# A Mamba-2 block with a low-rank gated feed-forward: the prologue reordered, B and C projected first, two groups of low-rank and transpose work moved

## The chip, the cores and the metric

The kernel runs on one core of one Trainium2 chip. The metric is the device time of one execution in microseconds (us). Engines: PE is TensorE, DVE is VectorE, ACT is ScalarE, POOL is GpSimd, SP is SyncE, which issues the DMAs here.

## The reference

Input x is 2 x 512 x 512 (batch, tokens, channels), all in fp32. Two sublayers in a row, each with a layer norm ahead of it and one behind it, then the residual:

```python
# sublayer 1: Mamba-2, 128 heads of 64, 8 groups with state 128, chunks of 128 tokens
proj = h @ in_proj_w.T                       # gate 8192 | x 8192, B 1024, C 1024 | dt 128
xBC  = silu(causal_conv4(xBC) + conv_b)
dt   = clip(softplus(dt + dt_bias), 0.001, 100);  A = -(1..128)
cs   = cumsum(dt * A) in a chunk
Y    = ((C B^T) * exp(cs_l - cs_s)) @ (x * dt)        # inside a chunk
     + exp(cs) * (C @ state)                          # from earlier chunks
     + x * D
state = state * exp(cs_last) + B^T @ (exp(cs_last - cs) * x * dt)
out  = (group_rms_norm(Y * silu(gate)) * norm_w) @ out_proj_w.T
# sublayer 2: hidden 1376, low-rank parts of rank 16, scaled by 2
lin(v, w, a, b) = v @ w.T + 2 * (v @ a.T) @ b.T
out  = lin(silu(lin(h, w1, A1, B1)) * lin(h, w3, A3, B3), w2, A2, B2)
```

## The kernel before

**Products.** Every large product is made of three fp32r matmuls: high x high, low x high, high x low (products3, line 1205). The high part of a weight slice is a cast on ACT (high, line 564), the low part a subtraction on POOL (low, line 434; DVE for output slices, line 830). Slices of 128 x 512 come by DMA on SP into four buffers raw, in the order of the list STREAM (line 80); the slices for projections, gates and up products have four buffers sw_h and sw_l, in the order of RING (line 97). SP issues a load only when the slice four places earlier has been split.

**Units.** The mixer runs in 16 units, one for each group and batch, in a pipeline over t: in step (t, c) with c from 0 to 3, unit u = t is projected and convolved, unit v = t - 1 is scanned in chunk c, and unit w = t - 2 is gated and projected out. X_AT (line 36) says which of the ten blocks of a unit (x blocks 0 to 7, B is 8, C is 9) are projected in which c, G_AT which gates, O_AT which output chunks. A projection (project, line 1222) is 12 matmuls into one of three banks; ACT makes the first tap of the convolution (first_tap, line 606) and casts the slice four places on, DVE makes the other three taps (taps, line 817), ACT the silu (conv_silu, line 624). At c = 0 PE first makes the Gram matrix of B and C (line 1228), turns B (line 1235), waits for the silu of x block 7 (line 1308) and turns x (line 1241). ACT also makes the decay matrices of the next chunk: four times four clamps (line 637), then exp (decays, line 648). Each engine's order is written out by hand.

**Prologue.** For both batches: layer norm (DVE statistics, POOL scale, DVE normalise, line 1045), PE transposes and their split (token_high, token_low), dt products (step_products, line 1348), dt and clip (step_sizes, softplus, step_clip, lines 1021, 729, 1030), cumulative sums (step_sums, keep_cumulative, lines 1359, 1039), their exps (keep_sums, line 742) and the transposes for them (step_turns, line 1369). SP stores the results to DRAM (store_sets, line 357) and reads them back for each chunk and group (load_sets, load_decays). Unit 0 is projected in between. The dt weight is the third slice in the stream.

**Middle and tail.** In the last step (t = 17) DVE also makes the norm and residual of batch 0 (tail0, tail1, lines 1094, 1101); PE turns its tokens ("mid", 0) between c = 1 and c = 2 (line 1405). The feed-forward takes, for each batch, the low-rank inputs (lora_low on PE, low_high on ACT, low_low on DVE: lines 1409, 773, 1114) and then 11 hidden tiles: up (line 1416), hidden, and down (line 1425) for the tile before. After the last tile come the low-rank output and the final norm of the batch on DVE (final, line 1131). A batch's lora_low comes after the final norm of the batch before in DVE's order. Bank order of the ring of three is written in xp_order (line 212).

## Time and profile before

| | |
|---|---|
| time, median of 3 runs | 1993.54 us (1991.92 to 2000.77) |
| the profiled execution | 2002.64 us, its span 2000.9 us |
| busy, share of the span | PE 92%, PE weight loads 74%, DVE 72%, ACT 65%, POOL 42% |
| mean granted clock of TensorE | 0.976 of full speed |
| the chain that ended last | PE 53%, ACT 17%, DVE 16%, issue 8%, DMA 3%, POOL 2% |
| HBM | 215.88 MB read, 5.24 MB written, 111 GB/s |

Busy is the time in which an engine has an instruction under way. The chain that ended last is followed back from the last instruction, at each step to what released it. The profile also lists every instruction in order of time; a row's bracket says how long its engine had been idle and what ended that.

### The profile page before, as it was taken

What the parts mean: (1) busy time and instruction counts of PE and PEld (TensorE: products, weight loads), DVE (VectorE), ACT (ScalarE), POOL (GpSimd) and SP (SyncE); (2) the same over time, 40 slices, a digit from 0 to 9 for tenths busy, and PEclk for the clock granted to TensorE, in tenths of its full rate; (3) what the DMA queues carried; (4) which work ended last, traced back from release to release, by engine and by line L of the source; (5) the groups of instructions that cost most, each with busy time, mean ns of one, the idle gap of its engine ahead of it and who ended that gap; (6) DMA issues with size and microseconds to landing.
All of it is one profiled execution on the core that took longest, in us unless ns stands there. A gap on an engine that the chain in (4) does not pass through costs nothing.

```text
span 2000.9 us, 27982 instructions
## 1 busy us (share of the span) xinstructions
PE 1836.9 (92%) x9936; PEld 1474.6 (74%) x9936; DVE 1433.6 (72%) x2124; ACT 1310.1 (65%) x2532; POOL 837.6 (42%) x632
## 2 busy tenths in 40 slices
PE   5578999999999999999999999999999988899797
PEld 4456777777777777777777777777778776677685
DVE  4378887888787878887888787878797877532312
ACT  4487777686767676877778687767677774333232
POOL 2022435343534444444435453444354433445353
PEclk9799999999999999999999999999999999899898
DMA  3243524252426242524252425242533342133332
GB/s 109 82 142 120 150 95 119 96 160 89 126 85 172 85 130 85 167 89 130 85 148 94 127 90 151 76 132 83 157 100 121 93 158 85 38 95 103 108 112 73
DMA packets 134250, 222.95 MB, mean 111 GB/s; under 512 B 11617, under 2 KB 65633, under 8 KB 125665
## 3 DMA queue, kind: packets, MB, share of 16 engines
q1 hardware_dynamic: 134112, 221.17, 36.1%
q8 instruction: 80, 1.31, 0.3%
q14 instruction: 58, 0.47, 0.1%
HBM read 215.88 MB, written 5.24 MB: 111 GB/s over the span
## 4 chain that ended last, share of the span: by engine, by line
PE 53%; ACT 17%; DVE 16%; issue 8%; DMA 3%; POOL 2%; SPq 0%; ACTq 0%; DVEq 0%; POOLq 0%
PE bank L1207 14%; PE bank L1209 13%; PE bank L1208 13%; ACT pm L645 4%; DVE ssum L920 3%; PE bank L1264 3%; DVE pm L872 3%; DVE x_ch L827 3%; DMA raw<-w_stream 3%; PE bank L1274 3%; ACT sw_h L573 2%; PE bank L1244 2%; PE bank L1258 1%; ACT L653 1%; ACT sg L673 1%
## 5 line engine op out<-in xcount | busy, mean ns | idle before, releaser
L441 POOL TENSOR_TENSOR sw_l<-raw,sw_h 128x512 fp32r<-128x512 f32 x334 | 463.5, 1394 | 830.7 <-ACT sw_h L573 830.3
L1207 PE MATMUL bank<-xT_h,sw_h 128*128 128x512 f32 x1336 | 549.2, 411 | 4.0 <-POOL sw_l L441 2.5
L1209 PE MATMUL bank<-xT_l,sw_h 128*128 128x512 f32 x1336 | 526.1, 394 | 0.0
L1208 PE MATMUL bank<-xT_h,sw_l 128*128 128x512 f32 x1336 | 525.7, 394 | 0.0
L827 DVE SCALAR_TENSOR_TENSOR x_ch<-bank,cpar,x_ch 128x511 f32<-128x511 f32 (+2 forms) x384 | 286.8, 747 | 68.4 <-ACT x_ch L621 59.3
L645 ACT ACTIVATE pm<-pm,gs 128x128 f32<-128x128 f32 x1024 | 321.4, 395 | 0.0
L1207 PEld LDWEIGHTS bank<-xT_h,sw_h 128*128 128x128 f32 x1336 | 255.0, 191 | 68.5 <-issue 16.7
L1208 PEld LDWEIGHTS bank<-xT_h,sw_l 128*128 128x128 f32 x1336 | 254.8, 191 | 56.6 <-issue 7.2
L1209 PEld LDWEIGHTS bank<-xT_l,sw_h 128*128 128x128 f32 x1336 | 253.9, 190 | 55.5
L479 POOL TENSOR_TENSOR yT_l<-x_ch,yT_h 128x512 fp32r<-128x512 f32 x128 | 188.6, 1493 | 152.3 <-ACT yT_h L666 152.3
L621 ACT ACTIVATE x_ch<-bank,cpar 128x512 f32<-128x512 f32 x128 | 99.6, 778 | 232.7 <-PE bank L1209 231.8
L1207 PE MATMUL bank<-wo_h,yT_h 128*128 128x512 f32 x600 | 241.4, 402 | 11.5 <-POOL yT_l L479 11.5
L1209 PE MATMUL bank<-wo_l,yT_h 128*128 128x512 f32 x600 | 235.0, 392 | 0.0
L1208 PE MATMUL bank<-wo_h,yT_l 128*128 128x512 f32 x600 | 234.8, 391 | 0.0
L914 DVE TENSOR_TENSOR x_ch<-x_ch,sg 128x512 f32<-128x512 f32 x128 | 117.5, 919 | 153.0 <-ACT sg L635 152.0
L573 ACT CAST sw_h<-raw 128x512 fp32r<-128x512 f32 x334 | 202.9, 614 | 23.8 <-DMA raw<-w_stream 19.0
L872 DVE TENSOR_TENSOR pm<-pm,cb 128x1024 f32<-128x1024 f32 x128 | 178.9, 1439 | 0.0
L1264 PE MATMUL bank<-pm,xdt 128*64 128x128 f32 x2048 | 142.5, 282 | 23.6 <-DVE pm L872 21.5
L1264 PEld LDWEIGHTS bank<-pm,xdt 128*64 128x64 f32 x2048 | 111.2, 138 | 47.2 <-issue 34.2
L1207 PEld LDWEIGHTS bank<-wo_h,yT_h 128*128 128x128 f32 x600 | 113.3, 189 | 39.5 <-issue 17.8
L1209 PEld LDWEIGHTS bank<-wo_l,yT_h 128*128 128x128 f32 x600 | 113.2, 189 | 24.7
L1208 PEld LDWEIGHTS bank<-wo_h,yT_l 128*128 128x128 f32 x600 | 113.5, 189 | 21.7
(116 smaller groups left out, 2572.4 us busy)
## 6 DMA issues: line engine op xcount, KB each, us to landing
raw<-w_stream SPq DMA_DIRECT2D x352, 256.0 KB, 3.8
pm<-css SPq DMA_DIRECT2D x64, 1024.0 KB, 4.8
ebc<-ecs SPq DMA_DIRECT2D x96, 256.0 KB, 4.6
raw<-f_stream SPq DMA_DIRECT2D x92, 256.0 KB, 2.8
acc<-x_in SPq DMA_DIRECT2D x8, 256.0 KB, 5.1
gsd<-acc SPq DMA_DIRECT2D x2, 1024.0 KB, 4.4
gs<-gsd SPq DMA_DIRECT2D x16, 128.0 KB, 3.4
x_ch<-x_in SPq DMA_DIRECT2D x8, 256.0 KB, 4.5
```

The costliest lines, as they stand in the source:

```text
L441: pool.tensor_tensor(sw_l[:, d, :], src, sw_h[:, d, :].bitcast(fp32), ALU.subtract).then_inc(s_lo, 1)
L479: pool.tensor_tensor(yT_l[:, d, :, :], x_ch[:, w % 3, 4 * h:4 * h + 4, tok(c)], yT_h[:, d, :, :].bitcast(fp32), ALU.subtract).then_inc(s_y ...
L573: act.copy(sw_h[:, SLOT[what], :], src).then_inc(s_hi, 1)
L621: act.activation(conv_of(u, k), xp_bank(("x", u, k))[:], ACT.Identity, bias=cpar[:, d, 5 * k + 4:5 * k + 5], scale=cpar[:, d, 5 * k + 3:5 ...
L645: last = act.activation(pm[:, d, h, :], pm[:, d, h, :], ACT.Relu, bias=gs[:, u % 2, R_CS + c, h:h + 1], scale=-1.0)
L827: dve.scalar_tensor_tensor(dst[:, sh:], src[:, 0:SEQ - sh], cpar[:, d, w:w + 1], dst[:, sh:], op0=ALU.mult, op1=ALU.add).then_inc(s_tap, 1)
L872: dve.tensor_tensor(part, part, cb[:, c:c + 1, :].to_broadcast([P, HH, CHUNK]), ALU.mult).then_inc(s_pm, 1)
L914: dve.tensor_tensor(dst, dst, sg[:, k % 2, :], ALU.mult).then_inc(s_yg, 1)
L1207: pe.matmul(to, lh, rh, start=first, stop=False)
L1208: pe.matmul(to, ll, rh, start=False, stop=False)
L1209: return pe.matmul(to, lh, rl, start=False, stop=last)
L1264: mm = pe.matmul(YD[j * HD:(j + 1) * HD, tok(n // 2)], xdt[:, head * HD:(head + 1) * HD], pm[:, pair(u, c) % 2, head, :], start=True, stop ...
```

## The change

The order of the ten blocks becomes B, C, 0, 1 ... 7 in all units, and the tables of counts follow it. In the prologue the dt slice comes first; POOL makes the input norm's scale ahead of any subtraction and that of batch 1 right after the first four slices; PE makes the dt products of batch 0 ahead of any projection; ACT and DVE get orders of their own in place of the pattern by c. PE's wait for block 7 at c = 0 becomes one for each half of the x transposes. The transposes of the mid norm of batch 0 move from ahead of c = 2 of the last step to ahead of c = 3, with DVE's add_out of one chunk pulled ahead of them. The low-rank inputs of batch 1 (slice A, product, both splits) move ahead of the last down product of batch 0 and its final norm. No instruction of arithmetic is added or taken away.

```diff
@@ line 33 @@
-X_AT = [[0, 1, 2], [3, 4, 5], [6, 7], [BLK_B, BLK_C]]
+X_AT = [[BLK_B, BLK_C, 0], [1, 2, 3], [4, 5], [6, 7]]
+X_ORDER = [k for ks in X_AT for k in ks]
@@ line 83 @@
             if t == 0 and c == 0:
-                every.insert(2, ("dt", 0, 0))
+                every.insert(0, ("dt", 0, 0))
     for b in range(BATCH):
-        every.append(("A", b, 0))
+        if b == 0:
+            every.append(("A", b, 0))
...
             every += [("w1", b, o), ("w3", b, o), ("aux", b, o), ("w2", b, o)]
+        if b + 1 < BATCH:
+            every.append(("A", b + 1, 0))
@@ line 178 @@
-        blocks = table((u, k) for u in range(NU) for k in range(NBLK))
+        blocks = table((u, k) for u in range(NU) for k in X_ORDER)
@@ line 188 @@
         s_red, s_rs, s_acc = sem("s_red"), sem("s_rs"), sem("s_acc")
-        n_tap = table((u, k, i) for u in range(NU) for k in range(NBLK) for i in range(TAPS - 1))
+        n_tap = table((u, k, i) for u in range(NU) for k in X_ORDER for i in range(TAPS - 1))
@@ line 214 @@
                 for c in range(NC):
-                    if (t, c) == (LAST, 2):
+                    if (t, c) == (LAST, 3):
@@ line 372 @@
             load_params(1)
-            while cursor[0] <= PLACE["x", 0, NBLK - 1]:
+            while cursor[0] <= PLACE["x", 0, X_ORDER[-1]]:
@@ line 456 @@
                     row = wo_h[96:128, B2S, :]
-                    pool.wait_ge(s_lo, n_lo["w2", a, OT - 1])
+                    pool.wait_ge(s_lo, n_lo["w2", a, OT - 1] if a + 1 == BATCH else n_lo["A", a + 1, 0])
@@ line 526 @@
             pool.wait_ge(s_half, 1)
-            for s in RING[:2]:
-                advance(s)
...
             advance(RING[SW - 1])
+            norm_scale(("in", 1))
...
                 step(0, c)
-                if c == 1:
-                    norm_scale(("in", 1))
@@ line 606 @@
                 act.wait_ge(s_use, n_use["x", u, k])
+                if k == X_ORDER[0]:
+                    act.wait_ge(s_par[d], 16 * (group_of(u) // 2 + 1))
                 if k == 0:
-                    act.wait_ge(s_par[d], 16 * (group_of(u) // 2 + 1))
@@ line 749 @@
             T_BANKS = [3, 5, 6, 7]
-            advance(RING[1])
+            def tap_first(k):
+                first_tap(0, k)
+                advance(ahead_of(("x", 0, k)))
+            advance(RING[0])
...
             advance(RING[SW - 1])
-            for c in range(NC):
-                if c == 1:
-                    softplus(0)
-                    keep_dt(0)
-                if c == 2:
-                    keep_sums(0)
-                    for kt in range(KT):
-                        token_high(("in", 1), kt, bank[T_BANKS[kt]])
-                if c == 3:
-                    softplus(1)
-                    keep_dt(1)
-                    keep_sums(1)
-                step(0, c)
+            softplus(0)
+            tap_first(BLK_B)
+            keep_dt(0)
+            tap_first(BLK_C)
+            conv_silu(0, BLK_B)
+            tap_first(0)
+            keep_sums(0)
+            tap_first(1)
+            conv_silu(0, BLK_C)
+            conv_silu(0, 0)
+            for kt in range(KT):
+                token_high(("in", 1), kt, bank[T_BANKS[kt]])
+            tap_first(2)
+            conv_silu(0, 1)
+            tap_first(3)
+            conv_silu(0, 2)
+            tap_first(4)
+            softplus(1)
+            keep_dt(1)
+            clamped(0, 0, 0)
+            tap_first(5)
+            clamped(0, 0, 1)
+            tap_first(6)
+            clamped(0, 0, 2)
+            keep_sums(1)
+            clamped(0, 0, 3)
+            decays(0, 0)
+            conv_silu(0, 3)
+            conv_silu(0, 4)
+            tap_first(7)
+            conv_silu(0, 5)
+            conv_silu(0, 6)
+            conv_silu(0, 7)
@@ line 776 @@
             step(LAST, 1)
+            step(LAST, 2)
...
                 token_high(("mid", 0), kt, xp_bank(("T", 0, kt)))
-            step(LAST, 2)
@@ line 795 @@
                 advance(("w3", b, 0))
-                low_high(b)
+                if b == 0:
+                    low_high(b)
@@ line 807 @@
                 advance(("B2", b, 0))
+                if b + 1 < BATCH:
+                    low_high(b + 1)
@@ line 948 @@
                 ring = [s for s in step_slices(t, c) if s[0] != "out"]
-                if pending(t, c):
+                if pending(t, c) and (t, c) != (LAST, 3):
@@ line 1042 @@
-            def input_norm(b):
+            def input_stats(b):
...
                 stats(("in", b), lambda j: acc[:, b, j, :])
+            def input_norm(b):
...
+            input_stats(0)
...
                 token_low(("in", 0), kt, bank[T_BANKS[kt]])
+            step_sizes(0)
+            input_stats(1)
+            step_clip(0)
+            taps(0, BLK_B)
+            keep_cumulative(0)
+            taps(0, BLK_C)
+            input_norm(1)
...
             taps(0, 1)
-            step_sizes(0)
-            taps(0, 2)
-            step_clip(0)
-            taps(0, 3)
-            input_norm(1)
-            taps(0, 4)
-            keep_cumulative(0)
-            taps(0, 5)
...
                 token_low(("in", 1), kt, bank[T_BANKS[kt]])
+            taps(0, 2)
+            step_sizes(1)
+            taps(0, 3)
+            taps(0, 4)
+            step_clip(1)
+            taps(0, 5)
+            keep_cumulative(1)
             taps(0, 6)
-            step_sizes(1)
             taps(0, 7)
-            step_clip(1)
-            keep_cumulative(1)
-            taps(0, 8)
-            taps(0, 9)
@@ line 1106 @@
             step(LAST, 1, tail1)
+            step(LAST, 2)
+            add_out(NU - 1, O_AT[2][1])
...
                 token_low(("mid", 0), kt, xp_bank(("T", 0, kt)))
-            step(LAST, 2)
@@ line 1139 @@
+            low_low(0)
             for b in range(BATCH):
-                low_low(b)
@@ line 1156 @@
                             token_low(("mid", 1), kt, xp_bank(("T", 1, kt)))
+                if b + 1 < BATCH:
+                    low_low(b + 1)
@@ line 1240 @@
                 m_free(("xt", u, c, h))
+                if c == 0:
+                    pe.wait_ge(s_csl, n_csl[u, 4 * h + 3])
@@ line 1304 @@
                         turn_b(v)
-                    if c == 0:
-                        pe.wait_ge(s_csl, n_csl[v, CT - 1])
@@ line 1376 @@
             pe.wait_ge(s_trl, KT)
+            step_products(0)
+            project(0, BLK_B)
+            project(0, BLK_C)
             project(0, 0)
+            step_sums(0)
             project(0, 1)
-            step_products(0)
+            step_turns(0)
             project(0, 2)
-            project(0, 3)
-            project(0, 4)
-            step_sums(0)
-            project(0, 5)
-            step_turns(0)
-            project(0, 6)
...
                 turn_tokens(("in", 1), kt, bank[T_BANKS[kt]], lambda j: scratch(1, j))
-            project(0, 7)
+            project(0, 3)
...
             step_products(1)
-            project(0, 8)
+            project(0, 4)
+            project(0, 5)
             step_sums(1)
+            project(0, 6)
             step_turns(1)
-            project(0, 9)
+            project(0, 7)
...
             step(LAST, 1)
+            step(LAST, 2)
...
                 turn_tokens(("mid", 0), kt, xp_bank(("T", 0, kt)), xn_of(0))
+            step(LAST, 3)
...
                 channels(("A", b, 0), b).then_inc(s_use, 1)
-            step(LAST, 2)
-            step(LAST, 3)
@@ line 1440 @@
+            lora_low(0)
             for b in range(BATCH):
-                lora_low(b)
@@ line 1450 @@
                             turn_tokens(("mid", 1), kt, xp_bank(("T", 1, kt)), xn_of(1))
+                if b + 1 < BATCH:
+                    lora_low(b + 1)
```

## Rows read from the trace of the kernel before

**Rows 1.** Part 1 of the page: an engine's busy time, share of the span, instructions.

```profile
PE 1836.9 (92%) x9936; PEld 1474.6 (74%) x9936; DVE 1433.6 (72%) x2124; ACT 1310.1 (65%) x2532; POOL 837.6 (42%) x632
```

**Rows 2.** Busy time of each engine by stretch, with granted clock and DMA.

```profile
110.00:1770.00 1660.00, 1572.85 (x8776) 1260.23 (x8774) 1325.60 (x1941) 1182.05 (x2318) 710.99 (x497) 0.99 0.37 113
```

**Rows 3.** PE in order of time, prologue: start, time (us), line, operation, count [idle before].

```profile
20.02 0.80 PE L1207 MATMUL bank<-xT_h,sw_h 128*128 128x512 f32 x1 [1.40 <-DVE xT_l L1013]
...
24.35 0.40 PE L1207 MATMUL bank<-xT_h,sw_h 128*128 128x512 f32 x1
...
27.09 0.22 PE L1207 MATMUL bank<-wo_h,xT_h 128*128 128x128 f32 x1
...
32.40 0.45 PE L1207 MATMUL bank<-xT_h,sw_h 128*128 128x512 f32 x1
...
45.09 2.08 PE L1364 MATMUL bank<-cf,x_ch 128*128 128x128 f32 x8 [4.26 <-DVE x_ch L1037]
...
62.18 1.12 PE L1372 MATMUL bank<-cf,x_ch 128*128 128x128 f32 x4 [8.82 <-DVE x_ch L1041]
...
92.31 2.07 PE L1364 MATMUL bank<-cf,x_ch 128*128 128x128 f32 x8 [11.01 <-DVE x_ch L1037]
...
108.86 2.05 PE L1232 MATMUL bank<-c_ch,b_ch 128*128 128x128 f32 x8 [7.54 <-ACT c_ch L626]
...
112.55 0.47 PE L1207 MATMUL bank<-xT_h,sw_h 128*128 128x512 f32 x1
```

**Rows 4.** PE, ACT and DVE in order of time, middle.

```profile
1721.21 0.60 ACT L635 ACTIVATE sg<-bank 128x512 f32<-128x512 f32 x1 [2.13 <-DVE x_ch L914]
...
1724.48 0.69 DVE L914 TENSOR_TENSOR x_ch<-x_ch,sg 128x512 f32<-128x512 f32 x1
...
1724.71 3.65 PE L1345 MATMUL bank<-cf,x_ch 128*128 128x128 f32 x16 [6.94 <-DVE x_ch L1006]
...
1730.99 0.77 PE L1207 MATMUL bank<-wo_h,yT_h 128*128 128x512 f32 x1 [2.63 <-POOL yT_l L479]
```

**Rows 5.** PE in order of time, the start of batch 1 of the feed-forward.

```profile
1884.32 0.76 PE L1422 MATMUL bank<-wo_h 128*128 128x512 f32 x1 [8.39 <-DVE wo_h L1117]
...
1894.26 0.50 PE L1422 MATMUL bank<-wo_h 128*128 128x512 f32 x1 [0.96 <-POOL wo_h L456]
```

**Rows 6.** POOL in order of time, prologue.

```profile
9.08 2.48 POOL L441 TENSOR_TENSOR sw_l<-raw,sw_h 128x512 fp32r<-128x512 f32 x2 [8.26 <-ACT sw_h L573]
```

**Rows 7.** DVE in order of time, prologue.

```profile
12.92 1.91 DVE L1006 TENSOR_SCALAR x_ch<-acc,mv,lnr 128x512 f32<-128x512 f32 x4 [3.31 <-POOL lnr L498]
...
43.16 0.69 DVE L1033 SCALAR_TENSOR_TENSOR x_ch<-x_ch 128x512 f32<-128x512 f32 x1 [4.59 <-ACT x_ch L733]
...
59.21 2.32 DVE L827 SCALAR_TENSOR_TENSOR x_ch<-bank,cpar,x_ch 128x511 f32<-128x511 f32 x3
```

**Rows 8.** ACT in order of time, prologue.

```profile
39.25 1.28 ACT L731 ACT_TABLE_LOAD   x1
40.55 0.63 ACT L731 ACTIVATE x_ch<-x_ch 128x512 f32<-128x512 f32 x1
...
103.78 2.46 ACT L645 ACTIVATE pm<-pm,gs 128x128 f32<-128x128 f32 x8
```

**Rows 9.** Busy time by stretch, granted clock, after the wait of 4.26 us.

```profile
45.00:50.50 5.50, 5.41 (x13) 3.34 (x14) 4.79 (x11) 4.26 (x6) 2.50 (x2) 0.50 0.00 0
```

**Rows 10.** PE and ACT in order of time, boundaries of units.

```profile
181.37 1.13 PE L1232 MATMUL bank<-c_ch,b_ch 128*128 128x128 f32 x8 [1.52 <-ACT c_ch L626]
...
278.82 0.63 ACT L626 ACTIVATE c_ch<-c_ch 128x512 f32<-128x512 f32 x1
...
285.46 1.05 PE L1232 MATMUL bank<-c_ch,b_ch 128*128 128x128 f32 x8
```

**Rows 11.** The chain that ended last, in order of time: start, time (us), what.

```profile
68.83 4.42 DMA gsd<-acc
...
74.11 8.01 DMA raw<-w_stream
```

## The prediction, made before the changed kernel was run

> **What bounds the kernel now.** I read the busy shares of the page first: TensorE (PE) is busy for 1836.9 of 2000.9 us [rows 1]. Then the table by stretches: in the 1660 us between 110 and 1770 PE is busy for 1572.9 us at a granted clock of 0.99 of full speed [rows 2]. So the long middle is PE's own work, and there only fewer matmuls would help. Then the order in time of PE, for its idle time. The prologue has four waits in a row, each on the chain that makes the step sizes (dt, its clip, its cumulative sums) or on the convolution of C: 4.26, 8.82, 11.01 and 7.54 us, 31.6 us in all, before the first projection of the next unit at 112.55 [rows 3]. Two further waits stand outside the steady part: 6.94 us for the transposes of the mid norm [rows 4] and 8.39 us for the low-rank inputs of the second batch [rows 5]. The change aims at these six. What remains is to ask what is late next.
>
> **Part 1, the prologue.** Every step is worked with durations of before; times are those that I expect on the new clock face, unless a row of before is named.
> (a) POOL stops running two subtractions (2.48 us) ahead of the input norm's scale, which takes 1.35 us more until the normalise starts at 12.92 [rows 6, 7]. The statistics end at 9.6, so the scale is done at 11.0 and the normalise starts there, 1.9 us earlier. PE's transposes and their copies follow unchanged, so its first product starts at 18.2.
> (b) The dt products come first. They take 5.3 us (27.09 to 32.40 [rows 3]); the projection that they displace took 4.33 (20.02 to 24.35 [rows 3]), 1.6 over the next one, since the clock was still low, so I add 1.5: end 24.9. DVE's two step-size operations 1.4, ScalarE's exp, table, ln 2.6 (40.55 to 43.16, the first table load lying in its idle time), DVE's clip 1.9: dA stands at 31.3 [rows 7, 8]. PE projects B, C and block 0 meanwhile, 2.72 each (24.35 to 27.09 [rows 3]), until 33.1. The wait of 4.26 is gone, with 1.8 us of cover; the statistics of batch 1 (2.8 us on DVE) lie inside the softplus.
> (c) The sums. Before, they took 5.28 (92.31 to 97.6) at the low clock; with no idle time ahead of them I take half, 2.7: end 35.8. Projection 1 runs to 38.5. DVE does the taps of B (2.24 for three) to 33.6 and the copy of the sums to 34.95, so the transposes find their data: the wait of 8.82 is gone. ScalarE's exps and copy end at 39.8, projection 2 at 41.7, batch 1's transposes at 43.4, projection 3 at 46.1, the same time as DVE's low halves. Second dt products 46.2 to 51.5, projection 4 to 54.2, projection 5 to 56.9.
> (d) **What is late next: ScalarE.** Its order puts first_tap(4) ahead of softplus(1), and that waits for projection 4, though dt is ready at 53.2. Tap and cast 1.3 (to 55.75), table, exp, table, ln 3.9, clip 1.9: dA at 61.6, and PE, done at 56.9, waits 4.7. The sums then run at the low clock (as before after the wait of 4.26, when it was 0.50 [rows 3, 9]): 5.3, to 66.9; projection 6 to 69.7, projection 7 to 73.
> (e) ScalarE from 59.6: copy 0.6, eight clamps 2.4 (1.2 per four [rows 8]), two tap-and-cast pairs 2.6, the second of them only after projection 6, so at 71.2; clamps 1.2, table 1.3, three exps and a copy 2.1: 75.9. Clamps 1.2, decays 2.0, table 1.3, two silus 1.1, tap and cast 1.3, DVE's taps of block 7 to 84.4, last silu 85.0. PE stands from 73.0 but for the Gram matrix and B's transposes (1.5), and projects B of the next unit at 85.4. Before, that unit's first projection was at 112.55: 27.1 us earlier. The clock takes 2.4 of it back: after some 9 us of idle PE its first 5.5 us run at 1.2 GHz in place of 2.4 (from 45 to 50.5, after the wait of 4.26, the granted clock was 0.50 [rows 9]), whereas at 112.55 it was up again. **Part 1 gives 24.7.** Bounds: 28 if the clock costs nothing and the handoffs are shorter; 19 if a weight slice is late (rival 1).
>
> The Trainium skill, "ScalarE: Activation LUTs", section "What ACT_TABLE_LOAD costs", adds a drain of 1.38 us to each load, 2.66 in all. The trace disagrees: the load at 39.25 takes 1.28, and the exp starts at 40.55 [rows 8]. By the page the four loads in (d) and (e) would give a gain of 19.2 for this part; I keep the row.
>
> **Part 2, B and C first in every unit.** No unit has more or fewer slices per chunk (3, 3, 2, 2), so each engine has the same work per step. What moves is what the Gram matrix waits for: C is done three chunks earlier, and the last silu (block 7 now) holds up only the second half of the x transposes. At one boundary there was a wait, 1.52 at 181.37 [rows 10]; Gram, B's transposes and the first x half (about 2 us) now cover it: **1.5**. At the others C's silu ended at 279.45 and Gram ran at 285.46 [rows 10]: 6 us of cover, nothing to win. The trace can't show the new order, so I bound it by that same 1.52 us, arising or vanishing at about one in four of the 14 other boundaries, plus or minus 5, and take 0, the value of the row with 6 us of cover.
>
> **Part 3, the mid transposes behind chunk 2.** Before: from the last gate (1717.6) PE waited 6.94, transposed 3.65, waited 2.63, and began the output projection at 1730.99 [rows 4]. Now it begins when y's halves exist: ScalarE's last gate silu starts at 1721.21, cast to 1722.3, POOL's scale until 1722.6, subtraction 1.25: 1723.9, 7 us earlier. The second half's gate product ends at 1725.17 [rows 4] and is in time. But the gap before it, 6.3 us, still lowers the clock, as the one of 6.94 did: out(0) takes 8.2 us (5.4 and 2.8 for the clock), square sums, out(1) to 1738.1. The transposes now stand there, with one extra wait each for add_out and for the first low half: to 1740.4. ScalarE's queue holds the next y cast behind the last transpose copy, and POOL subtracts it: 1743.0, a new wait of 2.6. out(2), sums, out(3) end at 1754.4, where they ended at 1757.4. That is 3.0, less about 0.8 for a dip of the clock after the new wait: **2.2**. Bounds 0.5 and 4.
>
> **Part 4, low-rank inputs of batch 1 before the last down projection.** The 8.39 [rows 5] came from DVE: it ran the final norm of batch 0 ahead of low_low(1). Now low_low(1) is first. Followed on: A's slice is cast only after the last hidden tile, so PE starts it 1.0 late; down and B2 follow with the same 1.4 wait as before; the first w1 runs at 1873.7. The final norm still occupies DVE, until 1883.8 by my count, no earlier than before, and hidden(1, 0) sits behind it: product, ScalarE's copy and the cast of aux, POOL's two subtractions, 3.1 us, so PE's low-rank matmul of tile 1 starts at 1886.9 after a new wait of 4.4. Before it started at 1894.26 [rows 5]: 7.4 earlier. The new wait lowers the clock as the 4.26 one did, for 5.5 us, 2.7: **4.7**. Bounds 3 and 7.4.
>
> **Sum.** 24.7 + 1.5 + 0 + 2.2 + 4.7 = 33.1 us. The profiled execution took 2002.64 (span 2000.9), so 1969.5 on its own terms. It lies 9.1 above the median 1993.54 (1991.92 to 2000.77), and I take the sum from the median, by which the result is measured: 1993.5 less 33.1, **1960.5** with rounding.
>
> **Rivals.**
> 1. A late weight slice (chance 0.15). After the store of the sets (4.42 us), the 1 MB decay load goes out ahead of the slices, and the first slice took 8.01 us on the chain that ended last [rows 11]. In the new order the slice is issued at 45.6, lands at 53.6 and is wanted at 55.1, with softplus(1) queued behind it. Only 1.5 us of cover; 8 us late costs 6.5: gain 26.5, 1967.
> 2. Parts 3 and 4 return nothing, since each leaves a wait (2.6 and 4.4) in place of the one removed (0.10): gain 26.2, 1967.
> 3. The prologue doesn't shorten as said, because ScalarE in program order is its bound throughout and the waits only change names (0.05): gain 10, 1983.
> 4. ScalarE stands still as long again as a table load takes (1.28 us) at each of the four loads in (d) and (e), which only the new order puts on the path (0.02): 5.1 less, gain 28, 1965. The page's drain is of that size.
> 5. Better: unit boundaries lose small waits I take for nothing (0.06): gain 45, 1948.
> 6. Slower (0.02). The second half of the x transposes now waits at every boundary for the silu of block 7. It comes 1.7 us after Gram's start, so the cover is 7.7 us; the loss begins where that silu ends more than 7.7 later than C's did, and eats the whole gain from 10.1 later (2.4 at each of 14 boundaries, 33 us). At 12 later: 14 times 4.3 is 60, less 33: 2021. For it speaks only that ScalarE's queue in chunk 3 is full; against it, that blocks 6 and 7 take exactly the places of B and C.
>
> **How the numbers follow.** Forecast 0.60, 1960.5; rivals as above. The range must leave out no more than 2 in 10: parts at their poor ends (19 + 0 - 5 + 0.5 + 3 = 17.5) give 1976, at their good ends (28 + 2 + 5 + 4 + 7.4) 1947; both at once are unlikely, so 1948 to 1974, which also holds rivals 1, 2, 4 and 5. A measurement of this kernel tells 0.5% (10 us) from no change: faster by more than that is all but rivals 3 (half) and 6, 0.95; within it 0.03; slower 0.02.
>
> **What would show it.** Right: no PE wait over 1 us between 18 and 56; then one of about 4.7 before the second sums and several before the first projection of unit 1 at about 85; a 1.5 us shorter boundary at t = 2; a wait of 2 to 3 before the third output projection; one of 4 to 5 before tile 1's low-rank matmul; starts of Gram in the steady part 100 and 104 us apart as before. Wrong: a cast waiting for DMA before softplus(1), steady units of another length, or a clock that stays up through the new waits.

## The result, and the profile after

The changed kernel took 1977.56 us (median of 5 runs, 1974.77 to 1986.66), the kernel before 1993.54 (5 runs, 1991.92 to 2000.86): ratio 0.9911, 95% interval 0.9882 to 0.9941. It is faster by 16.0 us, where the prediction said 33.1 and its range began at a gain of 19.5. The profiled execution took 1986.66 (span 1984.9), against a span of 2000.9 before, so the two traces can be compared: they differ by 16.0 as well.

| stretch, by PE's instructions | before | after | gain | forecast |
| --- | --- | --- | --- | --- |
| start to unit 1's first projection | 112.55 | 93.25 | 19.3 | 27.1 |
| to unit 2's first projection | 71.4 | 73.9 | -2.5 | -2.4 + 1.5 |
| to the last unit's Gram matrix (steady part) | 1428.8 | 1430.4 | -1.7 | 0 |
| to the tail's first low-rank product | 150.1 | 153.1 | -3.0 | 2.2 |
| to the end of the span | 238.0 | 234.2 | 3.9 | 4.7 |

Part 1 of the page and the table by stretches, of the kernel after, for [rows 1] and [rows 2]:

```profile
PE 1845.4 (93%) x9936; PEld 1482.0 (75%) x9936; DVE 1430.5 (72%) x2124; ACT 1300.6 (66%) x2528; POOL 837.2 (42%) x632
```
```profile
110.00:1770.00 1660.00, 1575.99 (x8740) 1263.11 (x8739) 1312.58 (x1930) 1168.28 (x2294) 711.97 (x501) 0.98 0.37 113
```

PE has the same 9936 matmuls and was busy 8.5 us longer for them, in a span 16 us shorter. So some 24 us of idle time went, and a third of that came back as more busy time for the same number of matmuls. PE in order of time shows where, against [rows 3]; columns as there:

```profile
14.61 3.65 PE L1381 MATMUL bank<-cf,x_ch 128*128 128x128 f32 x16 [14.61 <-DVE x_ch L1035]
19.65 0.47 PE L1243 MATMUL bank<-wo_h,xT_h 128*128 128x128 f32 x1 [1.40 <-DVE xT_l L1042]
19.93 0.41 PE L1244 MATMUL bank<-wo_h,xT_l 128*128 128x128 f32 x1
20.14 0.41 PE L1245 MATMUL bank<-wo_l,xT_h 128*128 128x128 f32 x1
...
29.95 0.73 PE L1243 MATMUL bank<-xT_h,sw_h 128*128 128x512 f32 x1
...
34.54 0.39 PE L1243 MATMUL bank<-xT_h,sw_h 128*128 128x512 f32 x1
...
68.84 2.08 PE L1400 MATMUL bank<-cf,x_ch 128*128 128x128 f32 x8 [4.46 <-DVE x_ch L1066]
...
83.24 1.16 PE L1268 MATMUL bank<-c_ch,b_ch 128*128 128x128 f32 x8 [2.71 <-ACT acc L751]
...
88.22 1.03 PE L1282 MATMUL bank<-cf,x_ch 128*128 128x128 f32 x4 [3.39 <-ACT x_ch L628]
92.52 1.08 PE L1282 MATMUL bank<-cf,x_ch 128*128 128x128 f32 x4 [3.25 <-ACT x_ch L628]
93.25 0.78 PE L1243 MATMUL bank<-xT_h,sw_h 128*128 128x512 f32 x1
```

Two of the four old waits are gone (4.26 and 8.82); those of 11.01 and 7.54 stand as 4.46 and as 2.71, 3.39 and 3.25. New is what stands between 19.65 and 34.54: the 48 short dt products start 0.21 us apart and last from 19.65 to 29.95, 10.3 us where they took 5.3 before, and projection B behind them takes 4.59 (to 34.54) in place of 2.72.

ScalarE in order of time, at the place where the prediction put "what is late next":

```profile
61.70 0.78 ACT L623 ACTIVATE x_ch<-bank,cpar 128x512 f32<-128x512 f32 x1 [5.57 <-PE bank L1245]
62.38 0.61 ACT L574 CAST sw_h<-raw 128x512 fp32r<-128x512 f32 x1
63.01 1.28 ACT L733 ACT_TABLE_LOAD   x1
64.30 0.63 ACT L733 ACTIVATE x_ch<-x_ch 128x512 f32<-128x512 f32 x1
```

It stood 5.57 us for projection 4, then ran tap, cast, table load and exp, in the order foretold. The weight slice of the cast was there. The load took 1.28 and the exp began 0.01 later.

DVE and POOL around the input norm, for [rows 6] and [rows 7]:

```profile
10.66 3.80 DVE L1035 TENSOR_SCALAR x_ch<-acc,mv,lnr 128x512 f32<-128x512 f32 x4 [1.57 <-POOL lnr L502]
...
10.60 1.26 POOL L447 TENSOR_TENSOR wo_l<-raw,wo_h 128x512 fp32r<-128x512 f32 x1
11.82 1.44 POOL L445 TENSOR_TENSOR sw_l<-raw,sw_h 128x512 fp32r<-128x512 f32 x1
```

The normalise starts 2.26 us earlier than before, and its four operations take 3.80 instead of 1.91. The two that run beside POOL's subtractions take 1.48 each, the two behind them 0.53 and 0.54.

The boundary at t = 2, for [rows 10]: Gram no longer waits, the second half of the x transposes does.

```profile
162.99 1.16 PE L1268 MATMUL bank<-c_ch,b_ch 128*128 128x128 f32 x8
...
166.78 0.66 PE L1282 MATMUL bank<-cf,x_ch 128*128 128x128 f32 x4 [1.76 <-DVE cb L878]
```

The middle, for [rows 4], with the granted clock over the start of the third output projection (the third figure from the end: 0.50):

```profile
1710.46 0.76 PE L1243 MATMUL bank<-wo_h,yT_h 128*128 128x512 f32 x1 [6.21 <-POOL yT_l L483]
...
1719.61 0.58 PE L1319 MATMUL bank<-cf,ssum 128*128 128x2 f32 x4 [0.59 <-DVE ssum L949]
...
1725.61 1.66 PE L1381 MATMUL bank<-cf,x_ch 128*128 128x128 f32 x12
...
1730.89 0.77 PE L1243 MATMUL bank<-wo_h,yT_h 128*128 128x512 f32 x1 [2.63 <-POOL yT_l L483]
```
```profile
1730.89:1736.50 5.61, 5.61 (x13) 4.43 (x14) 3.92 (x2) 1.79 (x5) 2.37 (x2) 0.50 0.01 3
```

The tail, for [rows 5]: PE, and what DVE does ahead of the hidden tile.

```profile
1862.21 1.19 PE L1494 MATMUL bank<-wo_h 128*128 128x512 f32 x4 [1.41 <-DVE wo_h L1197]
1876.74 0.64 PE L1457 MATMUL bank<-wo_h 128*128 128x512 f32 x1 [3.97 <-POOL wo_h L460]
...
1868.42 2.97 DVE L1170 TENSOR_SCALAR x_ch<-bank,mv,lnr 128x512 f32<-128x512 f32 x4 [2.08 <-POOL lnr L502]
1871.30 2.49 DVE L1174 TENSOR_TENSOR acc<-x_ch,acc 128x512 f32<-128x512 f32 x4
1873.71 0.68 DVE L1160 TENSOR_TENSOR sg<-bank,sg 128x512 f32<-128x512 f32 x1
```

### The profile page after: what moved, and what is told of

Same layout as the page of the kernel before. It is cut to its first block, busy times and chain, and to the rows that moved or that the text cites. A ratio compares the mean times of both kernels' runs of the same rounds, so it can differ in the third digit from the quotient of the medians.

```text
span 1984.9 us, 28007 instructions
## 1 busy us (share of the span) xinstructions
PE 1845.4 (93%) x9936; PEld 1482.0 (75%) x9936; DVE 1430.5 (72%) x2124; ACT 1300.6 (66%) x2528; POOL 837.2 (42%) x632
## 4 chain that ended last, share of the span: by engine, by line
PE 54%; ACT 17%; DVE 16%; issue 8%; DMA 2%; POOL 2%; SPq 0%; ACTq 0%; DVEq 0%; POOLq 0%
PE bank L1243 14%; PE bank L1245 14%; PE bank L1244 14%; ACT pm L647 4%; PE bank L1302 3%; DVE ssum L949 3%; DVE pm L901 3%; PE bank L1312 3%; DVE x_ch L856 2%; ACT sw_h L574 2%; DMA raw<-w_stream 2%; PE bank L1282 2%; ACT L655 1%; ACT sg L675 1%; PE bank L1296 1%
## 5 line engine op out<-in xcount | busy, mean ns | idle before, releaser
L445 POOL TENSOR_TENSOR sw_l<-raw,sw_h 128x512 fp32r<-128x512 f32 x334 | 458.8, 1380 | 817.0 <-ACT sw_h L574 816.7
L1243 PEld LDWEIGHTS bank<-xT_h,sw_h 128*128 128x128 f32 x1336 | 255.7, 191 | 68.5 <-issue 18.2
L1243 PE MATMUL bank<-wo_h,yT_h 128*128 128x512 f32 x600 | 242.9, 405 | 17.1 <-POOL yT_l L483 17.1
L1243 PEld LDWEIGHTS bank<-wo_h,yT_h 128*128 128x128 f32 x600 | 114.0, 190 | 45.7 <-issue 23.7
```

The source lines that it names most:

```text
L445: pool.tensor_tensor(sw_l[:, d, :], src, sw_h[:, d, :].bitcast(fp32), ALU.subtract).then_inc(s_lo, 1)
L1243: pe.matmul(to, lh, rh, start=first, stop=False)
```

## The experiments

Each edit is made on the changed kernel, but for the order alone. "Unit 1" below is the start of its first projection (93.25 after). Ratios are to the kernel before, with their 95% intervals; it was run again beside each group of experiments, at medians of 1996 to 2000 us, so totals are compared by the ratios and not by the microseconds. Each trace is of one execution. Four of them have the changed kernel's own prologue (the changed kernel, its repeat in number 10, and numbers 6 and 7, whose edits come later): their unit 1 starts at 93.25, 91.74, 92.76 and 90.49, 92.1 in the mean.

**1. Projection B ahead of the short products.** Is the loss in the prologue the place of the short products?

```diff
-            step_products(0)
             project(0, BLK_B)
+            step_products(0)
             project(0, BLK_C)
```

> The changed kernel with one line moved: PE projects block B ahead of the dt products of batch 0. Theory (the clock stays low while PE does only the 48 short 128-column products, and rises some 3 us after 512-column matmuls begin): projection B at the low clock, about 4.3 us, then the 48 products at 5.3 to 6 us in place of 10.3, so the products end at about 29.5 as now and projection B comes for nothing; unit 1's first projection starts about 5 us earlier than the 93.25 of the changed kernel, total down 5 us. Rival (the clock rises a fixed time after the start, whatever PE does; the 10.3 us are something else about these products): the products still take about 10, dt is ready 4.3 us later and the total goes up 0 to 4 us.

1976.39 us, ratio 0.9887 (0.9866 to 0.9909); unit 1 at 88.01. PE in order of time:

```profile
19.28 0.51 PE L1243 MATMUL bank<-xT_h,sw_h 128*128 128x512 f32 x1 [1.40 <-DVE xT_l L1042]
...
22.12 0.22 PE L1243 MATMUL bank<-wo_h,xT_h 128*128 128x128 f32 x1
...
27.42 0.45 PE L1243 MATMUL bank<-xT_h,sw_h 128*128 128x512 f32 x1
```

The same 60 matmuls take 8.1 us (2.84 and 5.30) in place of 14.9, and unit 1 starts 5.2 earlier. So the short products cost their 10.3 us by standing first, not by their number. Of the 5.2, 0.4 is a start of PE's transposes that was earlier by chance (14.24 for 14.61); against the mean of 92.1 unit 1 is 4.1 earlier. And one step of the expectation missed: projection B was to run at the low clock in 4.3 us, as it did first in the kernel before (4.33), and took 2.84, so here the clock was already up when it began. Why it was is not shown. In the total the gain over the changed kernel can't be told, as the intervals of 0.9887 and 0.9911 overlap.

**2. PE kept busy before the transposes.** Eleven (WARM) matmuls of 512 columns on a tile that POOL zeroes first, whose result nobody reads.

```diff
+            pe.wait_ge(s_heat, 1)
+            for _ in range(WARM):
+                pe.matmul(bank[0][:], heat[:, 0:P], heat[:], start=True, stop=True)
             pe.wait_ge(s_const, 16)
             for kt in range(KT):
                 turn_tokens(("in", 0), kt, ...)
```

> The changed kernel with 11 dummy matmuls (128x128 by 512 columns, fp32, of zeros) on PE from the start, while it waits for the input. Theory (low clock costs the prologue): the first transposes take 1.8 us in place of 3.65, the 48 dt products 5.3 in place of 10.3, projection B 2.7 in place of 4.6; the second dt clip and unit 1's first projection come 7 to 9 us earlier (93.25 to about 85), total down 7 to 9. Rival (the path does not run through PE's products): the stretch shortens but unit 1's first projection moves by under 2 us.

1977.46 us, ratio 0.9894 (0.9875 to 0.9913); unit 1 at 88.51. The transposes took 1.94 in place of 3.65 and the products began 0.11 us apart, but fell to 0.21 at 20.7. Their stretch in the table of busy times: PE busy throughout, granted clock 0.50.

```profile
20.80:26.00 5.20, 5.20 (x26) 5.20 (x25) 0.00 (x0) 0.00 (x0) 0.65 (x1) 0.50 0.43 124
```

The products took 8.1 us and projection B 4.93, where 5.3 and 2.7 were expected, and unit 1 came 4.7 earlier, not 7 to 9. What the edit bought for certain is the faster transposes. The quick start of the products is not shown to be its work: in number 10 and in experiment 7, without these matmuls, they also began 0.11 us apart, fell to 0.21 at 22.0 and 22.75, and took 8.74 and 7.86 us. In no execution did an early start at the high clock last through the short products when they stood first; that speaks for the order, not for a cold start alone.

**3. POOL's first subtractions held until the input norm is done.**

```diff
             norm_scale(("in", 0))
+            pool.wait_ge(s_xn, 1)
             advance(RING[SW - 1])
```

> The changed kernel with POOL's subtractions held until the first normalise is done (a wait on s_xn). Theory (DVE's four normalise operations took 3.80 us in place of 1.91 because POOL subtracts beside them): they take 1.9, PE's first transpose starts at 12.7 in place of 14.61, all of the prologue 1.9 earlier, unless the later low half of the dt weight is then what PE waits for (POOL then ends it at about 14, before the 17.7 at which it is needed). Rival (the slower normalise has another cause, such as the input's DMA still landing): still 3.8 us and no gain.

One run, 1976.63 us; unit 1 at 89.84. DVE and PE in order of time, and the table of busy times for PE's stretch:

```profile
10.90 1.91 DVE L1036 TENSOR_SCALAR x_ch<-acc,mv,lnr 128x512 f32<-128x512 f32 x4 [1.57 <-POOL lnr L502]
```
```profile
18.00 0.33 PE L1244 MATMUL bank<-wo_h,xT_h 128*128 128x128 f32 x1 [1.40 <-DVE xT_l L1043]
...
20.18 0.41 PE L1245 MATMUL bank<-wo_h,xT_l 128*128 128x128 f32 x1
20.39 0.42 PE L1246 MATMUL bank<-wo_l,xT_h 128*128 128x128 f32 x1
```
```profile
20.00:26.00 6.00, 6.00 (x32) 6.00 (x30) 0.00 (x0) 0.00 (x0) 1.58 (x2) 0.51 0.53 131
```

The normalise is back at 1.91 and PE's products start at 18.00, where step (a) had them at 18.2. Here too they began fast and fell, at 20.2, and took 8.36 us. Unit 1 is 3.4 us earlier. The part of it that comes from the shorter products is not shown to be POOL's doing, since number 10 has 8.74 us without the edit.

**4. ScalarE's softplus of batch 1 ahead of first_tap(4).**

```diff
-            tap_first(4)
             softplus(1)
+            tap_first(4)
```

(VectorE's clip of batch 1 goes ahead of the taps of block 4 with it.)

> The changed kernel with ScalarE's softplus(1) ahead of first_tap(4), and VectorE's clip of batch 1 ahead of the taps of block 4. Theory: the order on ScalarE made the wait of 4.46 us ahead of the second sums (ScalarE stood from 56.1 to 61.7 for projection 4 while the step sizes were ready at 60.3). The exp can start 2.7 us earlier: sums at 65.9 in place of 68.84, the wait 1.5, and the sums and the projection behind them less slow; the first projection of unit 1 3 to 4.5 us earlier (93.25 in the changed kernel). Rival: ScalarE's total work bounds the prologue, the tap and cast pushed back cost what the softplus wins, and unit 1 starts less than 1 us earlier.

1973.23 us, ratio 0.9858 (0.9841 to 0.9875); unit 1 at 86.48, 6.8 earlier, more than expected. PE:

```profile
64.91 1.16 PE L1400 MATMUL bank<-cf,x_ch 128*128 128x128 f32 x8 [0.49 <-DVE x_ch L1066]
```

The sums start 3.9 earlier after a wait of 0.49. Then they take 2.31 us to the next projection's start where they took 4.50 (68.84 to 73.34), and that projection 3.1 where it took 3.8. So of the 6.8, 2.9 is the clock that the wait of 4.46 had cost. Against the mean of 92.1 it is 5.6. The rival, that ScalarE's total work is the bound here, falls.

**5. The order of blocks alone, on the kernel before** (with the wait of the x transposes split by half, and the tables of counts that follow the order).

```diff
-X_AT = [[0, 1, 2], [3, 4, 5], [6, 7], [BLK_B, BLK_C]]
+X_AT = [[BLK_B, BLK_C, 0], [1, 2, 3], [4, 5], [6, 7]]
```

> The kernel before with the new block order alone (B, C, 0 to 7, and the wait of the x transposes split by half); prologue, middle and tail as before. Theory (the order is worth nothing in the steady part and saves only the wait for C's silu at the start of unit 1): the wait of 7.5 us at 108.9 goes or shrinks to some 4 us since blocks 6 and 7 now end the prologue; units from t = 3 on keep their lengths of 100 and 104 us; ratio 0.996 to 1.001. Rival (the new order costs in the steady part, the 3.4 us that the changed kernel lost between 184 and 1717): units get longer by 0.25 us each in the mean, total within 2 us of before or above it.

1998.05 us (10 runs), ratio 0.9993 (0.9981 to 1.0006). In the prologue the wait for C's silu becomes one for the last x block's:

```profile
106.90 1.09 PE L1248 MATMUL bank<-cf,x_ch 128*128 128x128 f32 x4 [5.81 <-ACT x_ch L628]
```

Unit 1 starts at 107.64 (112.55 before), unit 2 at 181.11 (183.99), and the steady part takes 1424.9 us (1428.8). Nothing of it can be told in the total: what part 2 gives or costs by itself is within the interval, 4 us of gain to 1 of loss, which holds the predicted 1.5 as well as nothing.

**6. The two ends undone.** Mid transposes back ahead of chunk 2, low-rank inputs of batch 1 back behind the last down projection.

```diff
             step(LAST, 1)
-            step(LAST, 2)
             for kt in range(KT):
                 turn_tokens(("mid", 0), kt, ...)
+            step(LAST, 2)
             step(LAST, 3)
@@
-                if b + 1 < BATCH:
-                    lora_low(b + 1)
                 down(b, OT - 1)
```

(and lora_low(b) back at the head of the batch; the other engines and the stream follow.)

> The changed kernel with the mid transposes put back ahead of chunk 2 of the last step and the second batch's low-rank inputs put back behind the first batch's last down projection; the prologue and the block order stay changed. Theory after the traces: the middle edit loses and the tail edit gains. From the first Gram matmul of the last unit to the first low-rank matmul of the tail the changed kernel takes 153.1 us and the kernel before 150.1; here 150 (3 shorter). From there to the last low-rank correction 220.4 and 224.3; here 224.3 (3.9 longer). Sum +0.9. Rival, the prediction's own terms: both edits gain (2.2 and 4.7), so the first stretch grows to 155.3 and the sum is 6.9 longer than the changed kernel.

1980.95 us, ratio 0.99 (0.9879 to 0.9921). Last Gram to the tail's first low-rank product 150.6 (153.1 after), from there to the last correction 224.3 (220.4 after). Both as the theory said, within 0.6. The tail edit gains 3.9. That the middle edit loses these two numbers don't show by themselves: the same stretch took 150.7 in number 10, with the edit in place, and part of the difference of 2.5 is the last unit's own way to its last gate (105.5 against 106.6). From the last gate on it is 45.1 against 46.5; number 10 takes that up. The kernel before's own row is back:

```profile
1703.64 3.65 PE L1372 MATMUL bank<-cf,x_ch 128*128 128x128 f32 x16 [6.93 <-DVE x_ch L1029]
```

**7. The two new waits taken away:** ScalarE casts y for the third output projection ahead of the transpose copies; VectorE's last additions of batch 0 go behind its next hidden tile.

```diff
             step(LAST, 2)
+            y_high(NU - 1, 2, 0)
+            y_high(NU - 1, 2, 1)
             for kt in range(KT):
                 token_high(("mid", 0), kt, ...)
@@
                     hidden(b, o)
+                    if b and o == 0:
+                        final_add(b - 1)
```

> The changed kernel with two edits in different stretches. Middle: ScalarE casts y's halves for the third output projection ahead of the mid transpose copies. Theory: the wait of 2.62 us before that projection goes, and with it the low clock in it (8.6 us in place of 5.4): the stretch from the last unit's Gram to the tail's first low-rank matmul goes from 153.1 to about 147.6. Rival: the transposes themselves or the earlier wait of 6.2 us keep the clock low, and only 2.6 come back (150.5). Tail: VectorE's final additions of batch 0 (2.4 us) move behind its first hidden tile of batch 1. Theory: the wait of 3.97 us before tile 1's low-rank matmul was VectorE's final norm, so 2.4 us of it go, up to 4 with the clock (220.4 to about 217.5). Rival: something else (the cast or POOL's subtraction of the auxiliary slice) is late next and less than 1 us goes.

1975.11 us, ratio 0.9871 (0.9856 to 0.9886). PE, middle and tail:

```profile
1713.01 0.58 PE L1326 MATMUL bank<-cf,ssum 128*128 128x2 f32 x4 [1.08 <-DVE ssum L951]
...
1728.71 0.58 PE L1326 MATMUL bank<-cf,ssum 128*128 128x2 f32 x4 [1.53 <-DVE ssum L951]
...
1864.04 0.50 PE L1464 MATMUL bank<-wo_h 128*128 128x512 f32 x1 [1.91 <-POOL wo_h L460]
```

Tail: the wait of 3.97 is 1.91 and the stretch 217.2 (220.4): the theory holds. Middle: the wait of 2.63 is gone and the third output projection runs in 5.7 in place of 8.6, but a wait of 1.53 for the square sums comes up behind it, and the fourth takes 7.3 in place of 5.75. The stretch is 151.4: 1.7 won where 5.5 were expected. From the last gate on it is 44.1 (46.5 in the changed kernel), and 44.1 and 45.7 in numbers 8 and 9. The theory named the right wait and overlooked its successor.

**8. All of 1, 3, 4 and 7 together.**

> All edits together on the changed kernel: B projected before the step-size products, POOL's first subtractions held until the input norm is done, softplus(1) ahead of first_tap(4), and the two edits of the middle and the tail. If the theories add up: unit 1's first projection at 83.5 to 85 (93.25 in the changed kernel), the middle 5.5 shorter, the tail 2.4 to 4 shorter, 17 us less than the changed kernel in all. If the prologue is bound by ScalarE's total work: unit 1 not before 87, and 10 to 12 us in all.

1961.52 us, ratio 0.9807 (0.979 to 0.9825). Unit 1 at 79.94, earlier than the 83.5 to 85 expected. Against the mean of 92.1 the separate gains of numbers 1, 3 and 4 were 4.1, 2.2 and 5.6, 11.9 in all, and here it is 12.1. They add up.

**9. ScalarE's order once more, on number 8** (keep_sums is split into keep_exps and keep_cs; VectorE copies the cumulative sums ahead of the taps of block 5):

```diff
-            tap_first(6)
-            clamped(0, 0, 2)
-            keep_sums(1)
-            clamped(0, 0, 3)
-            decays(0, 0)
-            conv_silu(0, 3)
-            conv_silu(0, 4)
+            keep_exps(1)
+            tap_first(6)
+            keep_cs(1)
             tap_first(7)
+            conv_silu(0, 3)
+            conv_silu(0, 4)
             conv_silu(0, 5)
             conv_silu(0, 6)
             conv_silu(0, 7)
+            clamped(0, 0, 2)
+            clamped(0, 0, 3)
+            decays(0, 0)
```

> All edits of the run before it in the study (B first, POOL held, softplus early, the middle's cast and the tail's split) and a new order on ScalarE between the second step sizes and unit 1: the exps of the sums ahead of first_tap(6), the copy and first_tap(7) next, then the silus, and the last two clamps and the decays behind the last silu at the price of one more table load; VectorE copies the cumulative sums ahead of the taps of block 5. Theory: ScalarE's order still sets the end of the prologue (waits of 2.71, 3.18 and 3.18 us ahead of unit 1, whose first projection is at 79.94). The exps start 3 us earlier and 3.3 us of clamps and decays leave the path: unit 1 starts 5 to 6.5 us earlier, at 73.5 to 75, and 5 us of it reach the end. Rival: the decays are then late for the scores, and the waits come back ahead of the first two y halves: unit 1 starts earlier, but its second y half (93.46) moves less than 3 us.

1959.57 us, ratio 0.9809 (0.9784 to 0.9834). PE:

```profile
71.14 0.66 PE L1294 MATMUL bank<-cf,x_ch 128*128 128x128 f32 x4 [1.99 <-ACT x_ch L629]
73.31 1.08 PE L1294 MATMUL bank<-cf,x_ch 128*128 128x128 f32 x4 [1.51 <-ACT x_ch L629]
```

The three waits of 2.71, 3.18 and 3.18 are 0, 1.99 and 1.51; unit 1 starts at 74.05 and its second y half at 87.41, both 6 us earlier: the theory holds and the rival falls. Yet unit 2 starts only 2.7 earlier: two projections of unit 1, at 112.04 and 131.06, took 4.58 and 4.01 where none of number 8's did, each behind a wait of 2.64 such as number 8 has too. In the total nothing can be told.

**10. The changed kernel again,** beside number 9.

> The changed kernel once more, beside the next version, as a measure of how far single stretches differ from one profiled execution to the next. Theory: what the accounts call scatter is that: the steady part within 3 us of 1430.4, the last unit's way to its last gate within 1.5 us of 106.6, while the stretch from the last gate to the tail's first low-rank matmul repeats at 46.5 us within 0.5, against 45.05 in the kernel before, so that part 3 costs 1.4 us. Rival: that stretch is scatter as well and comes out at 45 or less. The ratio to the kernel before again 0.991 (0.988 to 0.994).

1979.8 us (6 runs), ratio 0.9913 (0.9892 to 0.9933). Steady part 1427.2, last Gram to last gate 105.5, tail 218.8; last gate to the tail's first low-rank product 45.2, so the theory's "repeats at 46.5" misses: over the six executions with this middle it was 45.2 to 48.0 (mean 46.8), over the three with the old one 45.05, 43.99 and 45.07 (mean 44.7). The edit costs about 2 us, and the size is known to 1.

The prologue is the same program as in the comparison, and still its short products began fast here:

```profile
20.36 0.28 PE L1245 MATMUL bank<-wo_l,xT_h 128*128 128x128 f32 x1
20.48 0.28 PE L1243 MATMUL bank<-wo_h,xT_h 128*128 128x128 f32 x1
...
22.22 0.41 PE L1245 MATMUL bank<-wo_l,xT_h 128*128 128x128 f32 x1
22.43 0.41 PE L1243 MATMUL bank<-wo_h,xT_h 128*128 128x128 f32 x1
```
```profile
22.00:28.00 6.00, 6.00 (x30) 6.00 (x30) 0.00 (x0) 0.00 (x0) 1.64 (x2) 0.50 0.45 131
```

Products and projection B together took 13.1 us, and 14.9 in the comparison. Over the seven executions with the products first it was 13.0 to 14.9, over the three with B first (numbers 1, 8 and 9) 8.1 each time.

And the same wait, of 2.64 us in unit 1, stands in both executions of the same kernel; first the one of the comparison, then the repeat:

```profile
131.33 0.66 PE L1282 MATMUL bank<-cf,x_ch 128*128 128x128 f32 x4 [2.64 <-DVE st L932]
```
```profile
131.30:136.30 5.00, 4.97 (x17) 4.02 (x18) 4.03 (x5) 0.00 (x0) 0.00 (x0) 0.66 0.83 220
```
```profile
129.35 0.66 PE L1282 MATMUL bank<-cf,x_ch 128*128 128x128 f32 x4 [2.64 <-DVE st L932]
```
```profile
129.30:134.30 5.00, 4.95 (x24) 4.17 (x25) 4.73 (x6) 1.49 (x3) 0.13 (x1) 1.00 0.76 219
```

The first lowered the clock (0.66 over these 5 us, a projection of 4.59), the second did not (1.00).

## Why the prediction missed, step by step

- **What bounds the kernel**: right. All that moved lies outside the steady part, whose length stayed within the 1423 to 1431 us of all executions.
- **(a) The normalise 1.9 earlier: mis-sized, 0.4.** It started earlier than said (10.66 for 11.0), but the four operations of 1.91 became 3.80: the two subtractions of POOL that the edit moves behind the scale now run beside them. A duration was carried over from a place where POOL was idle; experiment 3 gives it back. The Trainium skill, "GPSIMD Engine Reference", section "1. Specifications", says that GpSimd shares its SBUF interfaces with VectorE, and that VectorE's instructions in a 2-port mode or with two SBUF inputs contend with it. The two rows fit, 3.80 beside POOL and 1.91 without; in which mode the normalise ran no trace shows.
- **(b) The dt products 5.3 and 1.5: the term that cost most.** Products and projection B took 14.9 us from the first start, where 9.5 were counted. The 5.3 was a duration from behind two projections; in its new place, first, it was 10.3, and the clock rose only within the projection behind it. The size varies from one execution to the next (13.0 to 14.9 us over seven), the miss does not: all are over 9.5. Experiment 1 takes these 14.9 to 8.1 by the order, and unit 1 comes 4 to 5 us earlier.
- **(c)** Right in form: the waits of 4.26 and 8.82 are gone and nothing over 1 us stands between 30 and 64, the first sums starting at 40.0. Everything is late by what (a) and (b) cost.
- **(d) and (e) ScalarE late next**: right. A wait of 4.46 where 4.7 was said, sums and next projection slow behind it, three waits before unit 1. Second sums to unit 1: 24.4 us measured, 23.8 counted. With sums 7.2 late (61.6 said, 68.84), unit 1 came 7.8 late (85.4 said). (a) and (b) are 6.8 of it. Experiment 4 shows that the order named was the cause.
- **The table loads**: 1.28 us and the exp 0.01 later, so the row of before was right, and the drain stated by the Trainium skill, "ScalarE: Activation LUTs", section "What ACT_TABLE_LOAD costs", was not seen here either: behind each of the four loads of (d) and (e) ScalarE goes on within 0.02. Rival 4 falls.
- **Part 2, 1.5 us**: not gained. Gram's wait went, and a wait of 1.76 for its mask (cb) came up two steps behind it, as in all executions of the new order (1.76 or 1.77). Steady part: 0, as said, to within what executions differ by (experiment 5).
- **Part 3, 2.2 us: the sign was wrong.** The steps held up to the wait of 2.63 (2.6 said), output projection at 1710.46 after a wait of 6.2 (6.3 said). The term that failed most is the 0.8 for the clock: the third output projection took 8.6 us in place of 5.6, 3.0. Another 0.9 is the first output projection (9.15 to its sums, 8.2 said), 0.35 the transposes (2.65 for 2.3). With these three the 2.2 become a loss of 1.3, and this pair of executions shows 1.4. Counted from the last gate: the first output projection starts 7.0 us earlier, as said; the transposes, 2.65, that stood in a gap of PE, now stand on its path with a new wait of 2.63 behind them; and the output projections, with the clock down twice, take 3.1 longer.
- **Part 4, 4.7 us**: 3.9, with the wait of 3.97 (4.4 said) where it was said, and by experiments 6 and 7 for the reason named. The nearness is in part luck: tile 1's low-rank matmul came 5.4 us earlier (7.4 said), and the clock behind the wait took 1.5 of it back (2.7 said).
- **The rivals.** The late slice (1) and the ScalarE-bound prologue (3) fall, and the steady part gained nothing (5). Of (2) half is true: part 3 returned nothing, part 4 did. Block 7's silu (6) did not show. None of them held the case that came, a displaced piece of work that costs twice as much in its new place.

The miss is 17.1 us: (a) and (b) 6.8 and what follows to unit 1 1.0, part 2 1.5, part 3 4.3 by the means of number 10, part 4 0.8. That is 14.4; the other 2.7 lie within what two executions of one kernel differ by in the steady part and the middle. That the sum was made from the lower median, and not from the profiled run, changed nothing.

## What to carry to other kernels

A duration goes with its place. Before carrying one over to a new position, ask what ran ahead of it on PE (short matmuls placed first after idle time took 7.9 to 10.3 us over seven executions, for 5.3) and what will run beside it (3.80 us beside POOL's subtractions for 1.91). Work that stands in a gap costs its engine nothing; moved out of the gap, it costs its time, the wait it opens, and the clock after that wait. And a wait's price is the wait plus the slow matmuls behind it: with the wait cut from 4.46 to 0.49 us, 4.0 us, unit 1 came 6.8 earlier. And one trace is one execution: look at a second of the same program before a difference of 2 us in one stretch is put down to an edit.

## What the runs showed that was not expected

- Between 19.65 and 29.95 PE was busy without a break, in matmuls of 128 columns 0.21 us apart; behind a projection the same matmuls stand 0.11 apart (experiment 1). Where they began fast, they fell to 0.21 in the middle of unbroken work, at a granted clock of 0.50 (experiments 2 and 3, number 10), the lower level of 1.2 GHz. Why it fell there is open. In none of the five executions with a projection right ahead of them did it happen (the kernel before, numbers 1, 5, 8 and 9: 5.3 us each time); in all seven without one it did, or they were slow from the start.
- In the changed kernel itself the clock column reads 1.00 over that same stretch, with the matmuls 0.21 us apart as at 0.50 in number 10. The spacing of the matmuls told the level there, not the column.
- The same wait of 2.64 us lowered the clock in one execution and not in the next. The stretch from unit 1 to unit 2 took 73.9 us in the first and 70.9 in the second. So executions of one kernel differ by some 3 us in one stretch, and an edit of that size has to be judged by its own stretch over several executions.
